# Eight of the sixteen z groups of a chunk placed between the pieces of the state-space scan

**Profiler page.** How to read it: one execution, slowest core, us unless ns; L and a number is a source line. 1 busy time by engine, 2 the same in 40 slices (tenths; PEclk the granted TensorE clock), 3 DMA queues, 4 the chain that set the end, 5 groups by cost and what they waited for, 6 DMA issues and landing times.

```text
span 3027.9 us, 54271 instructions; the slowest of 8 cores (3020.3 to 3027.9 us)
## 1 busy us (share of the span) xinstructions
PE 2717.3 (90%) x16264; PEld 1392.3 (46%) x16264; DVE 1995.5 (66%) x3475; ACT 1552.1 (51%) x2814; POOL 348.7 (12%) x841
## 2 busy tenths in 40 slices
PE   3299999999999999999999999999856999999998
PEld 1044544545454454545455454545433444444444
DVE  2166677777767777676767777676646656666664
ACT  2166566565656656565665656566442433433441
POOL 1001120111112010111201111120210000000000
PEclk9599999999999999999999999999988999999999
DMA  8824433333443334333343334433563435535531
GB/s 142 133 74 124 123 109 112 119 107 102 117 124 112 109 116 108 104 109 114 101 124 117 109 95 126 123 102 105 134 175 138 157 136 194 170 136 182 183 117 77
DMA packets 243744, 375.22 MB, mean 124 GB/s; under 512 B 143292, under 2 KB 176132, under 8 KB 233604
## 3 DMA queue, kind: packets, MB, share of 16 engines
q1 hardware_dynamic: 228388, 268.69, 27.2%
q0 software_dynamic: 15072, 103.06, 14.7%
HBM read 223.10 MB, written 155.19 MB: 125 GB/s over the span
## 4 chain that ended last, share of the span: by engine, by line
PE 82%; DVE 6%; issue 5%; another core or an unknown queue 4%; DMA 2%; ACT 1%; DVEq 0%; SPq 0%; ACTq 0%; POOL 0%; POOLq 0%
PE pb L602 29%; PE pb L624 14%; PE pb L637 14%; PE pb L651 14%; DVE mg L1134 3%; PE pb L660 3%; PE pb L613 2%; PE pb L731 2%; DVE S L1181 1%; DMA wr<-sp_wbc 1%; PE pb L735 1%; PE pb L691 1%; PE pb L687 1%; PE pb L701 0%
## 5 line engine op out<-in xcount | busy, mean ns | idle before, releaser
L1041 DVE SCALAR_TENSOR_TENSOR acc<-xp,cwc,acc 128x512 f32<-128x512 bf16 x768 | 572.9, 751 | 216.7 <-ACT acc L826 78.8
L602 PE MATMUL pb<-uF,wx 128*128 128x512 bf16 x2048 | 483.1, 382 | 61.7 <-ACT acc L826 59.5
L624 PE MATMUL pb<-xc,wr 128*128 128x512 bf16 x2048 | 461.0, 380 | 22.2 <-DMA wr<-sp_wbc 22.2
L602 PE MATMUL pb<-uF,wz 128*128 128x512 bf16 x2048 | 479.0, 379 | 0.0
L637 PE MATMUL pb<-wf,uF 128*128 128x512 bf16 x2048 | 468.3, 381 | 3.6 <-ACT uF L810 3.6
L602 PEld LDWEIGHTS pb<-uF,wx 128*128 128x128 bf16 x2048 | 201.3, 98 | 306.6 <-issue 68.2
L810 ACT ACTIVATE uF<-pb 128x1024 bf16<-128x1024 bf16 x192 | 185.2, 1017 | 304.5 <-PE pb L660 303.4
L602 PEld LDWEIGHTS pb<-uF,wz 128*128 128x128 bf16 x2048 | 200.6, 98 | 242.3 <-issue 1.1
L624 PEld LDWEIGHTS pb<-xc,wr 128*128 128x128 bf16 x2048 | 197.4, 98 | 247.0 <-issue 24.5
L637 PEld LDWEIGHTS pb<-wf,uF 128*128 128x128 bf16 x2048 | 195.3, 98 | 220.2 <-issue 9.0
L651 PE MATMUL pb<-wz,wx 128*128 128x512 bf16 x1024 | 228.2, 383 | 37.4 <-DVE wx L1223 26.0
(11 more groups left out here) (131 smaller groups left out, 3125.5 us busy)
## 6 DMA issues: line engine op xcount, KB each, us to landing
wr<-sp_wbc SPq DMA_DIRECT2D x128, 512.0 KB, 3.4
sp_z<-zst SPq DMA_DIRECT2D x128, 256.0 KB, 2.4
sp_xc<-xc SPq DMA_DIRECT2D x64, 512.0 KB, 3.3
sp_y<-xc SPq DMA_DIRECT2D x64, 512.0 KB, 4.0
xb<-x POOLq DMA_DIRECT2D x16, 1024.0 KB, 12.7
sp_x<-xb SPq DMA_DIRECT2D x16, 1024.0 KB, 3.9
wx<-sp_y POOLq DMA_DIRECT2D x8, 2048.0 KB, 11.3
wx<-sp_z POOLq DMA_DIRECT2D x8, 2048.0 KB, 19.1
```

Source lines behind the costliest of these rows:

```text
L602: mm = e.matmul(pb[:], w_[:, lo:lo + 128], uF[:, k * CH:(k + 1) * CH], start=(k == 0), stop=(k == KD - 1))
L624: mm = e.matmul(pb[:], wr[:, lo + k * 128:lo + (k + 1) * 128], xc[m % 2][:, k * CH:(k + 1) * CH], start=(k == 0), stop=(k == KI - 1))
L1041: e.scalar_tensor_tensor(out=acc[ot % 2][:], in0=xp[:, lo + k:lo + k + CH], scalar=cw[:, ot * 4 + k:ot * 4 + k + 1], in1=acc[ot % 2][:], o ...
```

**Old kernel.**

| what | value |
|---|---|
| time, median of 3 runs | 3031.33 us |
| the profiled execution: its own time | 3029.41 us |
| span of its slowest core | 3027.9 us (cores 3020.3 to 3027.9) |
| TensorE (PE) busy | 2717.3 us, 90% |
| VectorE (DVE) busy | 1995.5 us, 66% |
| ScalarE (ACT) busy | 1552.1 us, 51% |
| PE idle before D (L749), 200 to 2270 us, released by DVE btm | 41.3 us, 64 times |
| PE idle before Y (L731), 200 to 2270 us | 71.5 us |
| PE idle before the x and z groups (L602), 200 to 2270 us | 0.0 us |

**Computes.**

```python
x = x + 0.5 * (layernorm(x) @ sign(W_ffn).T)          # feed-forward, half weight
h = layernorm(x)                                      # x: (16, 4096, 1024)
xs = silu(causal_conv4(h @ Wx.T))                     # Wx: (2048, 1024)
z  = h @ Wz.T                                         # Wz: (2048, 1024)
b, c = xs @ Wb.T, xs @ Wc.T                           # 8 heads x 64 states
dt = softplus(xs @ Wdt.T + b_dt)
# per head, over the sequence:
#   state = exp(dt_t * a) * state + dt_t * b_t (x) xs_t ;  y_t = c_t . state
y = ssd_scan(xs, b, c, dt, -exp(log_a)) + d_param * xs
x = x + (groupnorm(y) * silu(z)) @ Wout.T             # norm over the whole sequence
x = x + 0.5 * (layernorm(x) @ sign(W_ffn).T)
```

**Modification.** For the chunks m > 0, eight z groups (8 to 15) leave the main stage and stand in the scan of chunk m-1, two in each of its four steps: one behind G, one behind Y. The store of each pair goes with them. The silu of the last x group and the last store of xs stand behind the first of these z groups. The number of x groups ahead of the first z group goes from three to four. The main stage of a chunk m > 0 is then four x groups, eight pairs of z and x, and four x groups. Chunk 0 and the last chunk's scan get no z groups in the scan.

```diff
-LEAD = 3
+NFILL = 8
+LEAD = 4
...
-def scan_steps(m):
+def scan_steps(m, fill):
     out = []
     for su in range(NSUB):
         out += [("Bt", m, su), ("G", m, su, 0), ("G", m, su, 1)]
+        out += fill[su][0]
         out += [("D", m, su, 0), ("D", m, su, 1)]
         out += [("Y", m, su, j) for j in range(4)]
+        out += fill[su][1]
         if su + 2 < NSUB:
             out.append(("xt", m, su + 2))
     return out

 def main_steps(m):
+    held = KI - NFILL if m > 0 else KI
     groups = [("x", m, ot) for ot in range(LEAD)]
     for ot in range(LEAD, KI):
-        groups += [("z", m, ot - LEAD), ("x", m, ot)]
-    groups += [("z", m, ot) for ot in range(KI - LEAD, KI)]
-    scan = scan_steps(m - 1) if m > 0 else []
+        if ot - LEAD < held:
+            groups.append(("z", m, ot - LEAD))
+        groups.append(("x", m, ot))
+    groups += [("z", m, ot) for ot in range(KI - LEAD, held)]
...
-        if kind == "z" and ot == KI - LEAD:
-            out += [("silu", m, KI - 1), ("xcst", m, 3)]
         if kind == "z" and ot % 2 == 1:
             out.append(("zst", m, ot // 2))
-    return out + scan
+    last = [("silu", m, KI - 1), ("xcst", m, 3)]
+    if m == 0:
+        return out + last
+    fill = []
+    for su in range(NSUB):
+        z = [("z", m, held + 2 * su + q) for q in range(2)]
+        fill.append((z[0:1] + (last if su == 0 else []),
+                     z[1:] + ([("zst", m, z[-1][2] // 2)] if z[-1][2] % 2 == 1 else [])))
+    return out + scan_steps(m - 1, fill)
...
 def last_steps():
-    out = scan_steps(m) + [("yst", m, j) for j in range(4)]
+    out = scan_steps(m, [([], [])] * NSUB) + [("yst", m, j) for j in range(4)]
```

**Outcome.** New time over old: 1.0168, so slower.

The kernel became slower by about 1.7%: it took 3081.39 and 3081.85 us, against 3029.93 and 3031.33 us before, a ratio of 1.0168 with a 95% interval of 1.0125 to 1.0212. The profiled execution took 3081.39 us, with a span of 3079.9 us on its slowest core, 52.0 us over the span before.

A forecast was written before the change was run, and what follows sets the result against it. VectorE was to bound the shortened main stage, moving the wait to the scan's head: 80.1 us a chunk against 78.1, plus 0.6 for the clock, 39 us in 15 chunks. Expected 3070 us, 8 times in 10 between 3040 and 3108.

The forecast's parts named there:

- VectorE becomes the limit of the main stage: Main stage: TensorE is through after 41.4 us, VectorE's x groups, statistics and gaps end only at 50.8 us.
- One of the two z groups of a step hides, the other does not: Scan steps after the first: z behind G hides in VectorE's run, z behind Y does not; 7.44 us each.
- Loss of a chunk: Main stage and scan: 80.1 us against 78.1 us before, with 0.6 us for the clock; 2.6 us in each of 15 chunks.
- the term for the clock: Head of the scan: D, Y and z run at a lower clock after the longer wait; 0.6 us a chunk, an estimate.
- The step that failed: Whole kernel: the only loss counted was 2.6 us in each of 15 chunks, 39 us, giving 3070 us.

**Why the prediction was right about the chunks, and what it left out.**

The main cause of the outcome: taking eight z groups out of the main stage frees TensorE after 41.4 us, but VectorE, which owes three taps for each of 16 x groups and four pairs of statistics, is through only about 9 us later (9.4 us in a chunk in the middle of the run, 0.5 us before). The scan starts with a product of VectorE (btm) in the same queue, so D waits at the head of every scan, 7.76 us in that chunk and 115.9 us in all. The waits that the z groups fill inside the scan's steps were worth 7.5 us a chunk. That is 2.2 us a chunk lost, 31 of the 52 us. A second cause, 19 us, is a load of weights (wr) at the end of the last chunk, which now stands in SyncE's queue behind 3 MB of other loads and stores that the moved z stores hold back.

**VectorE becomes the limit of the main stage: right.** The forecast had its taps end 50.8 us behind the start of the x groups; the trace shows 50.7 us (780.6 to 831.3). With one of the three taps cut, the changed kernel took 3038.8 us and no longer 3081.4, while the kernel before stayed where it was (ratio 1.0001, 0.9988 to 1.0014). So this tap cost nothing before the change and 43 us after it.

**One of the two z groups of a step hides, the other does not: right.** The forecast was 7.44 us for a step; the trace has 7.43 us against 5.71 us before. With one z group a step, behind G, the steps stayed at 5.71 us, apart from the first of some scans, and the time was 3005 to 3006 us, with a ratio of 0.9897 whose interval, 0.9765 to 1.0029, just includes no change.

**Loss of a chunk: right in sign, a little too large.** 2.6 us were forecast, 39 us in 15 chunks; measured were 2.2 us in each of 14 chunks, and none in the last, which has no statistics for a next chunk and where btm comes 6.7 us behind TensorE's main stage. Part of the excess was the term for the clock, 0.6 us a chunk: with the wait filled by repeated matmuls the clock stayed at full, and 14 chunks became only 4.5 us shorter, 0.3 us each. The first step does run up to 1.2 us longer at half clock, but only in some scans; in the others VectorE's run from btm to the state hides it.

**The step that failed: the sum ended with the chunks and put all that stands behind them at nothing.** It gave 3070 us, and the kernel took 3081.4 us, 11 us more. That it came so close is partly luck: the loss of the chunks was forecast 8 us too large, and a loss of 19 us at the end was left out. The term left out is a wait of TensorE for a DMA. The four b groups of the last chunk need one more load of weights, 512 KB, which SyncE issues 7.0 us behind the start of the dt group before and after the change. It landed 48.7 us after its issue, 29.4 us before (4.3 us in the median of all such loads), and TensorE waited 41.5 us in place of 22.2 us. The last z store now stands at the end of the scan that follows the last main stage, and SyncE issues behind it a load of 1 MB and four stores of 512 KB for the output stage. Before the change that load had landed ahead of the dt group. Now they all go out with the 4 MB of Wout that GpSimd loads at that time, and the weights land 0.9 us behind the last of them. The load of Wout, which waits for the last z group too, is not what moved: it starts 1.2 us behind the dt group before, 0.6 us behind it after. With the z groups of the last chunk alone put back, the load of 1 MB was again 8.5 us ahead of the dt group, Wout 1.2 us behind it, the wait was 22.2 us and the kernel took 3062.3 to 3064.4 us: 17 to 19 us less. A list of what waits for the last z group and its store, on every queue, would have shown the term.

The Trainium skill says, in Trainium Kernel Development and Optimization, Key Constraints, that DMAs issued from the SyncE, ScalarE and GpSimd queues all run on the same 16 DMA engines and interleave. The trace agrees: the loads and stores ahead of wr are issued by SyncE and the load of Wout by GpSimd, they are under way at the same time, and in the wait the DMA share of the changed kernel, a mean over its 16 DMA engines, stands at 0.93 to 1.08 (2220 to 2250 us, three windows of 10 us).

**Open.** Where the sequence changes (the eighth scan to the ninth) the changed kernel needs 142.6 us and the kernel before 138.6 us; that is 4 of the 31 us, and it was not taken apart. How far the loss in the chunks goes if the statistics alone are moved was not tried either; the last chunk, which has none, lost nothing. The change also puts a fourth x group ahead of the first z group, and no run separates this from the rest.

**What to carry to other kernels.**

Work that fills a wait has to come from somewhere, and there it was covering another engine. Before moving it, sum what each engine owes up to the first thing that the next stage needs from it, and compare with TensorE's shortened time: here 50.8 against 43.9 us. Take only as much filler as the other engine's slack allows, and only into places where it lies beside the chain and not on it; then list what waits for the last of the moved pieces, and what stands behind it in each queue: here a z store held back the loads and stores that SyncE had still to issue, and these a load that TensorE needed.

**What the runs showed of the hardware.**

In this kernel a clock at half cost less than its share of the time. In the changed kernel the mean granted clock of the cores was 0.955 to 0.958, before it was 0.978 to 0.979; with the wait filled by repeated matmuls it rose to 0.973 to 0.975, and the time stayed at 3079.6 to 3081.3 us. So most of the time at half clock was time in which TensorE waited anyway, or in which VectorE's run was the longer one. Only the steps that grew longer with it, by up to 1.2 us, were its price.

A load can be held up by what its own queue has issued ahead of it. The same 512 KB of weights landed 29.4 us after issue when the 1 MB load ahead of it in its queue had landed and three of the four stores ahead of it took 6.9 to 8.9 us, and 48.7 us after issue when this load took 21.8 us and the stores 36.2 to 50.1 us.
